# Routing the last feed-forward layer of a four-layer transformer block: tokens sorted by expert through DRAM

**Profile.** How to read it: one execution, slowest core, us unless ns; L and a number is a source line. 1 busy time by engine, 2 the same in 40 slices (tenths; PEclk the granted TensorE clock), 3 DMA queues, 4 the chain that set the end, 5 groups by cost and what they waited for, 6 DMA issues and landing times.

```text
span 1411.0 us, 21310 instructions
## 1 busy us (share of the span) xinstructions
PE 1132.7 (80%) x6436; PEld 863.4 (61%) x6436; DVE 736.7 (52%) x3068; ACT 510.2 (36%) x1160; POOL 217.4 (15%) x202
## 2 busy tenths in 40 slices
PE   2332633799888889988998889788998988689998
PEld 1121422699755559975655555676787777368887
DVE  3798987311355551135564846676347552544443
ACT  1213312244255554335564646233233132223221
POOL 2423221011000101110000200122212120201110
PEclk8556665799899989999999999799999999679999
DMA  4000000011000010130000000001110001001110
GB/s 172 1 1 1 0 1 1 1 45 45 30 0 0 0 60 31 45 134 1 1 0 0 0 0 0 1 1 45 46 60 0 15 15 43 3 0 46 45 45 15
DMA packets 9338, 33.43 MB, mean 24 GB/s; under 512 B 1082, under 2 KB 3522, under 8 KB 8258
## 3 DMA queue, kind: packets, MB, share of 16 engines
q1 hardware_dynamic: 8400, 28.71, 5.7%
q10 hardware_dynamic: 882, 4.11, 0.8%
HBM read 32.29 MB, written 0.52 MB: 23 GB/s over the span
## 4 chain that ended last, share of the span: by engine, by line
PE 64%; DVE 9%; ACT 4%; issue 4%; POOL 2%; DVEq 0%; ACTq 0%; POOLq 0%
PE ps L661 23%; PE ps L727 16%; PE ps L978 4%; PE ps L944 3%; ACT a_probs L1028 2%; PE ps L963 2%; PE ps L927 2%; DVE f_z L1421 2%; PE ps L1001 2%; PE ps L915 2%; PE ps L919 1%; DVE stat L1410 1%; POOL r L179 1%; PE ps L965 1%; PE ps L1356 1%
## 5 line engine op out<-in xcount | busy, mean ns | idle before, releaser
L727 PEld LDWEIGHTS ps<-wf_sb,f_h 128*128 128x128 f32 x2048 | 236.4, 193 | 3.5
L727 PE MATMUL ps<-wf_sb,f_h 128*128 128x128 f32 x2048 | 236.8, 276 | 0.0
L738 DVE SCALAR_TENSOR_TENSOR x_res<-ps,r_comb,x_res 128x128 f32<-128x128 f32 x256 | 72.2, 345 | 292.9 <-PE ps L727 292.7
L661 PE MATMUL ps<-f_xT_low,f_w_high 128*128 128x512 f32 x320 | 136.4, 426 | 2.8 <-ACT f_h L1381 1.3
L661 PE MATMUL ps<-xhat_r,wf_sb_r 128*128 128x512 f32 x320 | 129.3, 404 | 0.0
L661 PE MATMUL ps<-xhat_r,f_w_high 128*128 128x512 f32 x320 | 128.9, 403 | 0.0
L1028 ACT ACTIVATE a_probs<-ps,a_negmax 128x320 f32<-128x320 f32 x192 | 98.8, 526 | 80.6 <-DVE a_negmax L1073 80.6
L1073 DVE TENSOR_REDUCE a_negmax<-ps 128x1 f32<-128x320 f32 x192 | 80.8, 484 | 38.6 <-PE ps L950 31.1
L407 PE MATMUL ps<-consts_sb,a_prob 128*128 128x128 f32 x64 | 14.9, 409 | 96.2 <-POOL a_prob L570 77.7
L978 PE MATMUL ps<-a_probsT,a_v 128*64 128x256 f32 (+1 forms) x576 | 80.9, 399 | 4.6 <-ACT a_oT L1033 4.6
L661 PEld LDWEIGHTS ps<-f_xT_low,f_w_high 128*128 128x128 f32 x320 | 62.3, 195 | 27.2 <-DVE f_h L1580 12.8
(11 more groups left out here) (220 smaller groups left out, 2084.5 us busy)
## 6 DMA issues: line engine op xcount, KB each, us to landing
wf_sb<-wf_dram SPq DMA_DIRECT2D x24, 512.0 KB, 3.5
wf_sb<-wf_dram SPq DMA_DIRECT2D x8, 768.0 KB, 4.1
ws_sb<-ws_dram SPq DMA_DIRECT2D x4, 1024.0 KB, 5.5
wa_sb<-wa_dram ACTq DMA_DIRECT2D x1, 2048.0 KB, 8.2
ws_sb<-ws_dram SPq DMA_DIRECT2D x4, 512.0 KB, 6.1
wa_sb<-wa_dram SPq DMA_DIRECT2D x1, 1280.0 KB, 5.6
consts_sb<-consts_dram ACTq DMA_DIRECT2D x1, 1102.0 KB
rows_sb<-rows_dram SPq DMA_DIRECT2D x1, 1024.0 KB, 9.3
```

What stands on the lines that cost most here:

```text
L661: mm = nc.tensor.matmul(out, w, x, start=(n == 0), stop=(n == len(passes) - 1))
L727: mm = k.nc.tensor.matmul(k.ps[:, 4 + half, tt * P:(tt + 1) * P], h[:, half, f, tt * P:(tt + 1) * P], w(f), start=(f == 0), stop=(f == FC ...
L738: k.nc.vector.scalar_tensor_tensor(k.X[:, t, :], k.ps[:, 4 + half, tt * P:(tt + 1) * P], k.comb[:, t, bass.ds(e, 1)], k.X[:, t, :], ALU.mu ...
```

**Timings so far.**

- time, median of three runs: 1411.57 us
- span of the profiled execution: 1411.0 us
- TensorE busy (matmul): 1132.7 us, 80%
- VectorE, ScalarE, GpSimd busy: 736.7, 510.2, 217.4 us
- mean granted TensorE clock: 0.883 of full
- TensorE's share of the chain of waits: 64%

**Computes.**

```python
logits = x @ Wr
probs = jax.nn.softmax(logits, axis=-1)
topk_vals, topk_idx = jax.lax.top_k(probs, TOP_K)      # TOP_K = 2
out = jnp.zeros_like(x)
for i in range(TOP_K - 1):
    p = topk_vals[..., i:i + 1]
    ind = topk_idx[..., i]
    acc = jnp.zeros_like(x)
    for j in range(NUM_EXPERTS - 1):                   # 7 routed experts
        mask = (ind == j).astype(x.dtype)[..., None]
        acc = acc + _swiglu(x, Wu[j], Wg[j], Wd[j]) * mask
    out = out + ALPHA * p * acc                        # ALPHA = 2.0
out = out + _swiglu(x, Wu_s, Wg_s, Wd_s)               # up, gate 128 to 512, down 512 to 128
```

**Modification.** All expert weights of the last layer are loaded into a tile of eight slots (`w3`) behind the third layer's end. The shared expert is computed for all tokens as before, in split passes. For the routed ones the chosen expert of each token is made into one-hot rows in bf16; matmuls with a triangle of ones and with all ones give each token's rank within its expert and the count of each expert, and VectorE turns them into a position in a list in which every expert begins at a multiple of 128 (`pos`), and into the expert of each of 14 tiles of 128 positions (`eid`). GpSimd writes the normalized rows, with their weight and token number as two more columns, to a DRAM scratch by eight indirect writes, and four plain DMAs read them back in order. TensorE transposes them, and for each of the 14 tiles it reads the expert's number into a register and makes gate and up as fp32 products with the tokens on the partitions, transposes the hidden rows, and makes the down product. ScalarE applies the weight, and an indirect write for each tile sends the rows to a second scratch by token number; rows of unused positions carry a number out of bounds and are dropped. The scratch is read back, added to `X`, and stored in two halves. The scratch tensors are filled from an input at the start, the table of constants grows by 224 columns, and semaphores of earlier layers are shared between them. The loop of the last part is unrolled.

```diff
+SLOTS3 = (T * P + (E - 1) * (P - 1)) // P
...
+        sp.dma_start(k.xs_dram[:, :], d["empty"]).then_inc(k.s_empty, 16)
+        sp.dma_start(k.y_dram[:, :], d["empty"][0:T * P, 0:D]).then_inc(k.s_empty, 16)
...
+def expert_weights3(k, before):
+
+    s_w, s_split = {"shared": k.sem("f3_shared_loaded"), "routed": k.sem("f3_routed_loaded")}, k.sem("f3_shared_split")
+
+    @k.block.sync
+    def _(sp):
+        before(sp)
+        sp.dma_start(k.w3[:, E - 1, :], k.d["wf3"][E - 1, :, :]).then_inc(s_w["shared"], 16)
+        for e in range(E - 1):
+            sp.dma_start(k.w3[:, e, :], k.d["wf3"][e, :, :]).then_inc(s_w["routed"], 16)
+
+    @k.block.gpsimd
+    def _(pool):
+        w = k.w3[:, E - 1, 0:2 * F]
+        pool.wait_ge(s_w["shared"], 16)
+        k.nc.gpsimd.tensor_copy(k.ws2l[:, 0:2 * F], w).then_inc(s_split, 1)
+        pool.wait_ge(s_split, 1)
+        k.nc.gpsimd.tensor_tensor(k.ws2l[:, 2 * F:4 * F], w, k.ws2l[:, 0:2 * F].bitcast(F32), ALU.subtract).then_inc(s_split, 1)
...
+        def ranks():
+            pe.wait_ge(k.s_ranks, 2)
+            pe.wait_ge(s_oh, 1)
+            out = lambda a, n: k.ps[:, ROUTE, a:a + n]
+            oh = lambda a, b: k.oh16[:, a:b, :]
+            nc.tensor.matmul(out(T * E, T * E), k.before16[:, :], oh(0, T), start=True, stop=False)
+            for s in range(1, T):
+                nc.tensor.matmul(out(T * E + s * E, (T - s) * E), k.all16[:, :], oh(0, T - s), start=False, stop=(s == T - 1))
+            for t in range(T):
+                mm = nc.tensor.matmul(out(2 * T * E, E), k.all16[:, :], oh(t, t + 1), start=(t == 0), stop=(t == T - 1))
+            mm.then_inc(s_rank, 1)
+
+        shared_up(0, 0)
+        shared_up(0, 1)
+        ranks()
+        shared_up(0, 2)
+        shared_up(0, 3)
+        shared_up(1, 0)
+        shared_down(0)
+        shared_up(1, 1)
+        shared_up(1, 2)
+        shared_up(1, 3)
+        shared_down(1)
+
...
+        def up(s):
+            pe.wait_ge(s_xsT, s // 4 + 1)
+            if s == 0:
+                pe.wait_ge(s_eid, 1)
+                pe.wait_ge(s_w["routed"], 16 * (E - 1))
+                pe.wait_ge(s_h, 8)
+            if s >= 2:
+                pe.wait_ge(s_eh, s - 1)
+            expert[s] = pe.value_load(k.eid[0:1, s:s + 1], min_val=0, max_val=E - 1)
+            w = k.w3[:, bass.ds(expert[s], 1), :].rearrange("p o n -> p (o n)")
+            x = k.xsT[:, s * P:(s + 1) * P]
+            for g in (1, 0):
+                nc.tensor.matmul(k.ps[:, 2 * (s % 2) + g, :], x, w[:, g * F:(g + 1) * F], start=True, stop=True).then_inc(s_u, 1)
+
+        def turn(s):
+            pe.wait_ge(s_eh, s + 1)
+            if s < 2:
+                pe.wait_ge(s_xsT, s + 1)
+                if s == 1:
+                    pe.wait_ge(s_rows, 16 * T)
+            else:
+                pe.wait_ge(s_te, s - 1)
+            for f in range(FC):
+                mm = nc.tensor.transpose(k.ps[:, 6 + s % 2, f * P:(f + 1) * P], k.eh[:, s % 2, f * P:(f + 1) * P], ident)
+            mm.then_inc(s_t, 1)
+
+        def down(s):
+            pe.wait_ge(s_te, s + 1)
+            if s < 2:
+                pe.wait_ge(s_xsT, s + 3)
+            else:
+                pe.wait_ge(s_y, s - 1)
+            w = k.w3[:, bass.ds(expert[s], 1), 2 * F:3 * F].rearrange("p o n -> p (o n)")
+            for f in range(FC):
+                mm = nc.tensor.matmul(k.ps[:, 4 + s % 2, 0:D], k.ehT[:, s % 2, f * P:(f + 1) * P], w[:, f * P:(f + 1) * P],
+                                      start=(f == 0), stop=(f == FC - 1))
+            mm.then_inc(s_d, 1)
+
+        rows_T(0)
+        rows_T(1)
+        up(0)
+        rows_T(2)
+        rows_T(3)
+        up(1)
+        turn(0)
+        for s in range(2, SLOTS3):
+            up(s)
+            turn(s - 1)
+            down(s - 2)
+        turn(SLOTS3 - 1)
+        down(SLOTS3 - 2)
+        down(SLOTS3 - 1)
...
+        def gate(s):
+            act.wait_ge(s_u, 2 * s + 1)
+            if s >= 2:
+                act.wait_ge(s_eh, s - 1)
+            nc.scalar.activation(k.eg[:, s % 2, :], k.ps[:, 2 * (s % 2) + 1, :], ACT.Silu).then_inc(s_g, 1)
+
+        def y_out(s):
+            act.wait_ge(s_d, s + 1)
+            nc.scalar.activation(k.ey[:, s, :], k.ps[:, 4 + s % 2, 0:D], ACT.Identity, scale=k.xs[:, s, D:D + 1],
+                                 bias=0.0).then_inc(s_y, 1)
...
+        v.tensor_tensor(k.oh16[:, :, :], const(k, "iota8").unsqueeze(1).to_broadcast([P, T, E]),
+                        k.ixf[:, :, 0:1].to_broadcast([P, T, E]), ALU.is_equal).then_inc(s_oh, 1)
+        for half in range(2):
+            dve.wait_ge(s_hi, b_hi + half + 1)
+            cols = slice(half * 512, (half + 1) * 512)
+            v.tensor_tensor(xl[:, cols], k.xT[:, cols], xh[:, cols].bitcast(F32), ALU.subtract).then_inc(s_lo, 1)
...
+        dve.wait_ge(s_rank, 1)
+        rank = k.ps[:, ROUTE, T * E:2 * T * E].rearrange("p (t e) -> p t e", e=E)
+        count = k.ps[:, ROUTE, 2 * T * E:2 * T * E + E]
+        st.add(v.tensor_tensor(k.over[:, :, :], count.unsqueeze(2).to_broadcast([P, E, E]),
+                               const(k, "tiles").unsqueeze(1).to_broadcast([P, E, E]), ALU.is_gt))
+        st.wait()
+        st.add(v.tensor_reduce(k.tiles8[:, :], k.over[:, :, :], AX, ALU.add))
+        st.wait()
+        st.add(v.tensor_tensor(k.ahead[:, :, :], k.tiles8[:, :].unsqueeze(1).to_broadcast([P, E, E]),
+                               const(k, "below").rearrange("p (a b) -> p a b", b=E), ALU.mult))
+        st.wait()
+        st.add(v.tensor_reduce(k.start8[:, :], k.ahead[:, :, :], AX, ALU.add))
+        st.wait()
+        st.add(v.tensor_tensor(k.at8[:, :, :], rank, k.start8[:, :].unsqueeze(1).to_broadcast([P, T, E]), ALU.add))
+        st.add(v.tensor_tensor(k.past[:, :, :], k.start8[0:1, 1:E].unsqueeze(1).to_broadcast([1, SLOTS3, E - 1]),
+                               const(k, "starts")[0:1, 0:SLOTS3].unsqueeze(2).to_broadcast([1, SLOTS3, E - 1]), ALU.is_le))
+        st.wait()
+        st.add(v.tensor_tensor(k.at8[:, :, :], k.at8[:, :, :], k.oh16[:, :, :], ALU.mult))
+        st.wait()
+        st.add(v.tensor_reduce(k.posf[:, :], k.at8[:, :, :], AX, ALU.add))
+        st.add(v.tensor_reduce(k.eidf[:, :], k.past[:, :, :], AX, ALU.add))
+        st.wait()
+        v.tensor_copy(k.pos[:, :], k.posf[:, :]).then_inc(s_pos, 1)
+        v.tensor_copy(k.eid[:, 0:SLOTS3], k.eidf[:, :]).then_inc(s_eid, 1)
...
+        def hidden(s):
+            dve.wait_ge(s_g, s + 1)
+            dve.wait_ge(s_u, 2 * s + 2)
+            if s >= 2:
+                dve.wait_ge(s_t, s - 1)
+            v.tensor_tensor(k.eh[:, s % 2, :], k.ps[:, 2 * (s % 2), :], k.eg[:, s % 2, :], ALU.mult).then_inc(s_eh, 1)
+
+        def turned(s):
+            dve.wait_ge(s_t, s + 1)
+            if s >= 2:
+                dve.wait_ge(s_d, s - 1)
+            v.tensor_copy(k.ehT[:, s % 2, :], k.ps[:, 6 + s % 2, :]).then_inc(s_te, 1)
+
+        hidden(0)
+        for s in range(1, SLOTS3):
+            hidden(s)
+            turned(s - 1)
+        turned(SLOTS3 - 1)
+        for half in range(2):
+            dve.wait_ge(s_back[half], 16)
+            dve.wait_ge(s_acc, 2)
+            x = k.X[:, HALF * half:HALF * (half + 1), :]
+            v.tensor_tensor(x, x, k.er[:, HALF * half:HALF * (half + 1), :], ALU.add).then_inc(s_sum, 1)
+
+    @k.block.gpsimd
+    def _(pool):
+        pool.wait_ge(k.s_empty, 32)
+        pool.wait_ge(s_pos, 1)
+        for t in range(T):
+            nc.gpsimd.indirect_dma_start(out=k.xs_dram[:, :], out_offset=bass.IndirectOffsetOnAxis(ap=k.pos[:, t:t + 1], axis=0),
+                                         in_=k.xw[:, t, :], in_offset=None).then_inc(s_rows, 16)
+        for s in range(SLOTS3):
+            pool.wait_ge(s_y, s + 1)
+            nc.gpsimd.indirect_dma_start(out=k.y_dram[:, :],
+                                         out_offset=bass.IndirectOffsetOnAxis(ap=k.xs[:, s, D + 1:D + 2].bitcast(U32), axis=0),
+                                         in_=k.ey[:, s, :], in_offset=None, bounds_check=T * P - 1,
+                                         oob_is_err=False).then_inc(s_sent, 16)
+
+    @k.block.sync
+    def _(sp):
+        sp.wait_ge(s_rows, 16 * T)
+        for c, (a, b) in enumerate(chunks):
+            sp.dma_start(k.xs[:, a:b, :], k.xs_dram[a * P:b * P, :].rearrange("(s p) c -> p s c", p=P)).then_inc(s_xs[c], 16)
+        sp.wait_ge(s_sent, 16 * SLOTS3)
+        for half in range(2):
+            rows_ = slice(half * HALF * P, (half + 1) * HALF * P)
+            sp.dma_start(k.er[:, HALF * half:HALF * (half + 1), :], k.y_dram[rows_, :].rearrange("(t p) d -> p t d", p=P))\
+                .then_inc(s_back[half], 16)
+    return s_sum
...
+        first = expert_weights3(k, ready_ff)
+        s_xT = normalize(k, ready, wide=k.xw)
+        s_sum = ffn3(k, s_xT, first)
...
+            out = d["out"].rearrange("(t p) d -> p t d", p=P)
+            for half in range(2):
```

(164 more changed lines are left out.)

122 lines of the change are left out of this document (66 added, 56 removed).

**After the run.** New time over old: 0.9487, so faster.

The changed kernel takes 1338.92 us, median of four runs (1338.34 to 1340.53), against 1411.69 us (1409.82 to 1412.72) for the kernel before, measured beside it. The ratio is 0.9487, with a 95% interval of 0.9473 to 0.9500: 73 us, or 5%, less.

What follows compares the result with a forecast made beforehand. TensorE bounds the last layer; seven expert passes, about 134 us, go. First transposed rows at 1285.5, 14 tiles at 4.8 us (67) to 1353, tail to 1369, under 1 us at the start: 1370 us, range 1350 to 1396.

Steps and rivals of the forecast that it cites:

- the main cause: Last feed-forward layer: TensorE sets the pace, and seven of eight expert passes, about 134 us, go.
- the tail: After the last tile: drain 3 us, indirect write 5, read back 4, sum and store 4, ending at 1369.
- the price of a tile: Routed tiles on TensorE: 16 matmuls at 3.57 us plus 1.2 us for registers, 4.8 us each, 67 us for 14.
- an allowance for the start of the program: Kernel start: larger constants and the emptying of the scratch add under 1 us.
- the register term: Each routed tile: reading the expert number into a register and the register addresses add 1.2 us.
- The head of the part: Last layer's start: input split waits behind expert choice, so the shared expert starts some 4 us later, ending near 1278.
- The moving of the rows: Before the tiles: eight writes at 1.5 us, landing 3 to 4; read back 1284, first transposed rows 1285.5, after shared expert.
- The rival: The 22 indirect writes at 6.5 us each hold up the tiles; kernel near 1425 us; slower by over 0.2%: chance 0.03.
- The milder form: Routed tiles: a tile at 6 us because of register loads gives 1386 us; no chance of its own.

**Why the gain was larger than forecast.**

The prediction had the direction and the main cause right, and the sizes of the new work wrong. It said 1370 us, 42 us less; the kernel took 1338.9 us, 73 us less.

**The main cause of the gain.** TensorE was the limit of the last part from end to end, and seven of its eight passes over all 1024 tokens are replaced by 14 tiles of 128 tokens. With two experts left out of the old loop the kernel took 1372.9 us in place of 1411.5, 38.7 us less, and its trace 38.2 us, so a pass is worth 19.1 us and seven are worth 133.7 us. The 14 tiles take 3.05 us each, 41.4 us from the first to the last full turn; with 16 tiles the kernel took 1346.0 us, 7 us more, for 6.1 us of added TensorE work. A dense pass costs 19.1 / 8 = 2.39 us for 128 tokens, less than the 3.05 us of a routed tile: the tile is the dearer way to compute, and the gain comes from doing 14 in place of 56.

**The account, from the two traces.** Removed: 133.7 us. Added: tiles, 41.4; the transposes and the copy ahead of them, 2.2 (1281.98 to 1284.16 us); the later start of the shared expert, 3.4; the shared expert itself, 28.4 us (1253.54 to 1281.98) in place of 21.6 (the 155.3 us of before less seven passes), 6.9; the tail, 13.1 in place of 5.0, 8.1 (2.4 of it are TensorE's last products). That is 62.0, and 133.7 - 62.0 = 71.7 us, the difference of the part; with the 0.6 us ahead of it, the 72.3 us between the spans.

**The step that failed: the price of a tile.** The prediction had "16 matmuls of the size that took 3.57 us for sixteen" and "1.2 us for reading the expert number into a register and for the register addresses", 4.8 us a tile and 67 us in all. It is 3.05 us and 42.7 us for fourteen, and that is 24.5 of the 31 us missed. Of the rest 1.3 us are the earlier start of the first tile, 2.9 us the tail, 1.3 us the last products, which fall into that tail and not into the 41.4 us of the loop, and up to 1 us an allowance for the start of the program. The error in the price had two parts, of 16.8 and 6.3 us; the last 1.4 us are rounding and the gate and up products, which at 1.72 us are slightly cheaper than eight times 0.22.

The larger is the register term, 14 x 1.2 = 16.8 us. In the loop it measured zero: with the expert of each tile fixed in the program the kernel took 1339.2 us against 1338.9, and the tile 3.05 us both times. Only ahead of the first tile, where no product covers it, does a read show, as 1.0 us of a single wait. The prediction added the term to the time of the products, as if the two took turns, and did not ask whether the sequencer could do it meanwhile. The Trainium skill, in "TensorE: Matmul & The Clock Gate", section "Part 2: What happens when you issue a matmul", says that the engine's sequencer goes on to the next instruction once it has handed one to the array. The zero measured here agrees with that.

The smaller part is the transposes. An fp32 transpose of 128 x 128 costs 0.11 us (0.44 us for four), half of the 0.22 us of an fp32 product of that size, which makes 14 x 0.45 = 6.3 us. No run varies the transposes; this part is read from the traces alone. The trace of the kernel before had the price already, outside the rows that the prediction used: in the second layer's attention two such transposes take 0.22 us in the chain of waits, and a transpose is listed as one part where an fp32 product is listed as two.

```profile
505.54 0.22 PE ps L963 x2
505.75 0.11 PE ps L965
```

For the products the Trainium skill, in "FP8 and Floating Point Precision", section "TensorE Precision Notes", gives four passes through the array for true fp32. The trace agrees: a product of 512 columns took 0.86 us, which is four times the 0.213 us that 512 cycles last at 2.4 GHz. The single passes of the split products, also of 512 columns, took 0.23 us at the full clock (2.80 us for twelve).

**The head of the part.** The prediction had the shared expert beginning 4 us later, and ending near 1278 us. The first is right in size (3.4 us), and on the path: with the split put back ahead of the choice the part took 3.3 us less in the trace, and the kernel 1336.1 us. The end came at 1282.0 us. What it missed is that the same VectorE queue carries the positions and the shared hidden blocks: TensorE stood 3.0 us while the positions and the first hidden block were made. The traces divide the 6.9 us that the shared expert costs more: 3.0 us are that wait; 1.4 us the wait for the last hidden block, with nothing left to do meanwhile; 1.4 us the 48 split products, 16.0 us against 14.6 for the first expert before, with the granted clock at 0.50 once more for 3 us behind the wait; 0.5 us the down products (7.6 against 7.1 us); and 0.4 us the matmuls of the ranks. That leaves 0.2 us.

**The moving of the rows.** The prediction had the rows back at 1284 us, behind the shared expert and so on the path. They were back some 5 us before it ended: with the rows written twice, 10.1 us more of writes, TensorE waited only 5.1 us for them. The positions were there at 1261.8 us and not at 1264, a write took 1.27 us and not 1.5, the last one had landed 2.3 us after its start and not 3 to 4, and the load took about 3 us and not 4. So the rows' way to the experts is free as the kernel stands, and the first tile started at 1284.2 us, 1.3 us ahead of the forecast. That this term came out nearly right is luck: the rows came 7 us earlier and the shared expert ended 4 us later than was said, so that the one took the place of the other on the path.

**The tail.** The prediction's 16 us from the last tile to the end (3 for the drain, 5 for the last indirect write, 4 for the read back, 4 for the sum and the store) measured 13.1. With the way back through DRAM left out the kernel took 1333.8 us, 5.1 us less (5.9 in the trace): a landing of 2.2 us and a load of 3.2 us, where the forecast had 5 and 4, and little else, because all writes but the last three fall between tiles.

**The rival.** Twenty-two indirect writes at 6.5 us each were named as the way to slower, a price that no row stood behind. They take 0.96 to 0.98 us of GpSimd each, start 1.27 us apart where nothing holds them, and have landed 2.2 to 2.3 us after their start (medians). The Trainium skill, in "DMA: Bandwidth & Descriptors", section "Anatomy of one DMA — SWDGE (gpsimd) path", gives a fixed cost of about 2.0 us for a transfer on this path; the landing measured here is close to that. The milder form, a tile at 6 us because of register loads, falls with the register term.

What stays open: the division of the 6.9 us of the shared expert is read from the traces, and no run tried a part of it; what the kernel would gain with the first hidden block ahead of the positions on VectorE is not known. Nor do the runs show why the shared expert's 32 down products took 7.6 us in the changed kernel and 7.1 before.

**What to carry to other kernels.**

A register read or a computed address for an engine whose queue is full of long instructions need not add to the time of those instructions: here 14 tiles cost the same with and without them. Ask first what runs beside such work, put the doubt into the range and not into the sum, and look for the one place where nothing covers it.

A stage that moves data through DRAM costs what sticks out behind the work it runs beside. Find the work that covers it, and the slack, before adding its parts up. Where it does stick out, count what a wait costs TensorE in clock as well: here 7.4 us for a wait of 5.1.

When every expert of a dense layer is computed for all tokens, sorting the tokens can pay even if a sorted tile costs more than the same tokens in a dense pass, here 3.05 against 2.39 us. What decides is how many tiles are left, here 14 of 56.

**What the runs showed of the hardware.**

- An fp32 transpose of 128 x 128 took 0.11 us at 2.4 GHz, and an fp32 product of the same size 0.22 us.
- An indirect write of 128 rows of 520 bytes took GpSimd 0.96 us, the next began 1.27 us after it, and it had landed 2.3 us after its start. Sixteen such writes in place of eight left the shared expert at 28.5 us, against 28.4, and with and without 14 writes beside the loop the tile took 3.05 us.
- A wait of 5.1 us, behind a stretch at the full clock, cost TensorE 7.4 us: the granted clock was 0.50 in the 4 us from its end on, and the eight transposes there took 1.99 us, 0.25 each, against 0.11 us each at the full clock.
- Reading the expert's number into a register and addressing by it cost nothing beside TensorE's products (3.05 us a tile with and without), and 1.0 us ahead of the first tile, where nothing covered it.
